# Earlier first products, and a reordered last stretch of the attention stage, in a decoder layer

## The edit

Five things are changed. Twenty-eight products of a tile of ones with itself, which nothing reads, stand ahead of TensorE's first transposes. The transpose of the first rows of maxima goes to the end of chunk 6, their copy and loads go ahead of chunk 7's other work, and the first three score tiles of unit 0 no longer wait for the last parts. From the unit after `LAST_ROWS` on, the score tiles rotate through four banks and not three, and all four of the next unit stand ahead of the present unit's `values`. The sums of magnitudes come first among the preparing products, the products for the keys third, and VectorE makes a ternary weight before and after the masked values, then the masked keys. `out_proj` of chunk 0 comes three units earlier, `t2` one.

```diff
+WARM_UP = 28
...
-TAIL_OUT = LAST_ROWS + 7
-TAIL_T2 = GROUPS * UNITS - 2
+TAIL_OUT = LAST_ROWS + 4
+TAIL_T2 = GROUPS * UNITS - 3
...
-ST_BANKS = 3
+ST_TAIL = 4 * (LAST_ROWS + 1)
+ST_BANK = [n % 3 if n < ST_TAIL else ((ST_TAIL % 3, (ST_TAIL + 1) % 3, (ST_TAIL + 2) % 3, 3)[(n - ST_TAIL) % 4])
+           for n in range(EXPS)]
+ST_BEFORE = {n: max(k for k in range(n - 4, n) if k >= 0 and ST_BANK[k] == ST_BANK[n])
+             for n in range(3, EXPS) if n != ST_TAIL + 3}
...
# SyncE
-                    if c == NCH - 1 and m == 1:
-                        m_rows(0, 0, 0)
...
             for c in range(2, NCH):
+                if c == NCH - 1:
+                    m_rows(0, 0, 0)
                 phase_a(c)
...
# ScalarE
             for c in range(NCH):
+                if c == NCH - 1:
+                    m_copy(0)
                 part1(c, 0)
...
                 part1(c, 1)
-                if c == NCH - 1:
-                    m_copy(0)
...
# VectorE
             dve.wait_ge(prep_mm, 1)
+            dve.tensor_scalar(thr[:, 0, :], ps[:, 5, 0:P:P // 2], 1.0 / (E * F), ABS_EPS, ALU.mult, ALU.add).then_inc(prep_done, 1)
...
+            t_split(0, w_fc, t_fc)
             for b in range(B):
                 dve.wait_ge(prep_mm, 2 + b // 2)
                 dve.tensor_tensor(v2b[:], ps[:, 6 + b // 2, (b % 2) * E:(b % 2 + 1) * E], b_v2[:],
...
+            t_split(1, w_p, t_p)
             dve.wait_ge(prep_mm, 4)
-            dve.tensor_scalar(thr[:, 0, :], ps[:, 5, 0:2], 1.0 / (E * F), ABS_EPS, ALU.mult, ALU.add).then_inc(prep_done, 1)
+            for m in range(KT):
+                src = ps[:, 5, m * B * CTX:(m + 1) * B * CTX].rearrange("p (b t) -> p b t", b=B)
+                for h in range(8):
+                    i = dve.tensor_scalar(kbd[:, :, (m * 8 + h) * CTX:(m * 8 + h + 1) * CTX], src, b_k2[:, m:m + 1], head_mask[:, h:h + 1],
+                                          ALU.add, ALU.mult)
...
             for k in range(2):
                 x1_half(0, k)
             x1_stats(0)
...
-                if i == 0:
-                    x1_apply(0)
-
+            x1_apply(0)
...
# TensorE
+                if c == NCH - 1 and half == 0:
+                    pe.wait_ge(m_copied, 1)
...
-                if c == NCH - 1:
-                    pe.wait_ge(v_copied, 2 * NCH)
-                    pe.wait_ge(m_split, 1)
-                    pe.transpose(ps[:, 2, 0:P], msp[:], ident[:]).then_inc(m_transposed, 1)
...
                 pair(6)
-
+                if c == NCH - 2:
+                    pe.wait_ge(v_copied, 2 * (NCH - 1))
+                    pe.wait_ge(m_split, 1)
+                    pe.transpose(ps[:, 2, 0:P], msp[:], ident[:]).then_inc(m_transposed, 1)
+
+            pe.wait_ge(const_set, 1)
+            for n in range(WARM_UP):
+                pe.matmul(ps[:, 7, 0:P], ones[:], ones[:], start=True, stop=True)
...
# prepare(n)
+                if n <= 1:
+                    if n == 0:
...
+                        pe.wait_ge(abs_summed, 4)
+                        for h in range(2):
+                            i = mm(ps[:, 5, 0:P].rearrange("p (i r) -> p i r", i=2), ones[:],
+                                   abs_sum[:, h, :, None].broadcast_to([P, 2, P // 2]), h, 2)
+                        i.then_inc(prep_mm, 1)
...
# scores(U, k)
-                if n >= ST_BANKS:
-                    pe.wait_ge(exp_done, n - ST_BANKS + 1)
+                if n in ST_BEFORE:
+                    pe.wait_ge(exp_done, ST_BEFORE[n] + 1)
+                elif n >= ST_TAIL:
+                    pe.wait_ge(max_reduced, TILES)
+                    pe.wait_ge(m_copied, HALVES)
...
+            pe.wait_ge(v_copied, 2 * NCH)
+            for k in range(3):
+                scores(0, k)
             pe.wait_ge(parts_ready, 4 * NCH)
             pe.wait_ge(max_reduced, EARLY_TILES)
-            for k in range(4):
-                scores(0, k)
+            scores(0, 3)
...
                 scores(U + 1, 2)
+                if U > LAST_ROWS:
+                    scores(U + 1, 3)
                 values(U)
-                if LAST_ROWS < U <= LAST_ROWS + 4:
+                if LAST_ROWS < U <= LAST_ROWS + 3:
                     prepare(U - LAST_ROWS - 1)
...
-                scores(U + 1, 3)
+                if U <= LAST_ROWS:
+                    scores(U + 1, 3)
```

More of the change, by code:

```diff
@@ L636, in exps @@
                     act.wait_ge(st_done, n + 1)
-                    act.activation(prob[:, U % 2, j // 2, j % 2, :], ps[:, n % ST_BANKS, :], ACT.Exp).then_inc(exp_done, 1)
+                    act.activation(prob[:, U % 2, j // 2, j % 2, :], ps[:, ST_BANK[n], :], ACT.Exp).then_inc(exp_done, 1)
             def abs_part(i):
@@ L979, in _, with t_split @@
             dve.wait_ge(prep_mm, 1)
[L980 to L985, removed]
+            dve.tensor_scalar(thr[:, 0, :], ps[:, 5, 0:P:P // 2], 1.0 / (E * F), ABS_EPS, ALU.mult, ALU.add).then_inc(prep_done, 1)
             n += 1
-            dve.tensor_scalar(b_q2[:], b_q2[:], float(D) ** -0.5, None, ALU.mult).then_inc(prep_done, 1)
+            dve.wait_ge(prep_done, n)
+            dve.tensor_scalar(thr[:, 1, :], thr[:, 0, :], 0.5, None, ALU.mult)
+            dve.tensor_scalar(thr[:, 2, :], thr[:, 0, :], -0.5, None, ALU.mult).then_inc(prep_done, 1)
             n += 1
+            dve.wait_ge(prep_done, n)
+            dve.wait_ge(f_weights, F_LOADS)
+            neg = Ks[0][:].rearrange("p a t -> p (a t)")
+            def t_split(i, w, ternary):
+                nonlocal n
+                wf = w[:].rearrange("p k n -> p (k n)")
+                dve.tensor_scalar(neg.bitcast(F32R), wf, thr[:, 2, i:i + 1], None, ALU.is_lt).then_inc(prep_done, 1)
+                n += 1
+                dve.wait_ge(prep_done, n)
+                dve.scalar_tensor_tensor(out=ternary[:].rearrange("p k n -> p (k n)").bitcast(F32R), in0=wf,
+                                         scalar=thr[:, 1, i:i + 1], in1=neg,
+                                         op0=ALU.is_gt, op1=ALU.subtract).then_inc(prep_done, 1)
+                n += 1
+                dve.wait_ge(prep_done, n)
+            t_split(0, w_fc, t_fc)
             for b in range(B):
@@ L1001, in _ @@
                 dve.wait_ge(prep_done, n)
+            t_split(1, w_p, t_p)
             dve.wait_ge(prep_mm, 4)
-            dve.tensor_scalar(thr[:, 0, :], ps[:, 5, 0:2], 1.0 / (E * F), ABS_EPS, ALU.mult, ALU.add).then_inc(prep_done, 1)
+            for m in range(KT):
[3 more added lines that the diff above has]
+                                          ALU.add, ALU.mult)
+            i.then_inc(prep_done, 1)
             n += 1
-            dve.wait_ge(prep_done, n)
-            dve.tensor_scalar(thr[:, 1, :], thr[:, 0, :], 0.5, None, ALU.mult)
-            dve.tensor_scalar(thr[:, 2, :], thr[:, 0, :], -0.5, None, ALU.mult).then_inc(prep_done, 1)
+            dve.tensor_scalar(b_q2[:], b_q2[:], float(D) ** -0.5, None, ALU.mult).then_inc(prep_done, 1)
             n += 1
-            dve.wait_ge(prep_done, n)
-            dve.wait_ge(f_weights, F_LOADS)
             for k in range(2):
@@ L1315, in prepare @@
             def prepare(n):
[L1316 to L1319, removed]
+                if n <= 1:
+                    if n == 0:
+                        pe.wait_ge(c_weights, C_LOADS)
+                        pe.wait_ge(max_reduced, TILES)
[5 more added lines that the diff above has]
+                        i.then_inc(prep_mm, 1)
+                    for b in (2 * n, 2 * n + 1):
+                        for k in range(KT):
+                            i = mm(ps[:, 6 + n, (b % 2) * E:(b % 2 + 1) * E],
+                                   ctx_dup[:, k, b, :, :].rearrange("p c t -> p (c t)"), w_v2[:, k, :], k, KT)
+                elif n == 2:
+                    pe.wait_ge(prep_done, 1)
                     for m in range(KT):
@@ L1323, in prepare @@
                                    w_k2[:, k, m * P:(m + 1) * P], ctx_dup[:, k, :, 0, :], k, KT)
[L1324 to L1329, removed]
+                else:
                     pe.wait_ge(prep_done, PREP_STEPS - 1)
@@ L1332, in prepare @@
                         i = mm(ps[:, 5, 0:E], lb[:, t, :], t_p[:, t, :], t, HT)
[L1333 to L1337, removed]
                 i.then_inc(prep_mm, 1)
@@ L1374, in scores @@
                     pe.wait_ge(m_loaded, 16 * HG * (U // KB + 1))
-                if n >= ST_BANKS:
-                    pe.wait_ge(exp_done, n - ST_BANKS + 1)
-                pe.matmul(ps[:, n % ST_BANKS, :], stack(Ks[g], j, ROWS, slice(kb * P, (kb + 1) * P)),
+                if n in ST_BEFORE:
+                    pe.wait_ge(exp_done, ST_BEFORE[n] + 1)
+                elif n >= ST_TAIL:
+                    pe.wait_ge(max_reduced, TILES)
+                    pe.wait_ge(m_copied, HALVES)
+                pe.matmul(ps[:, ST_BANK[n], :], stack(Ks[g], j, ROWS, slice(kb * P, (kb + 1) * P)),
```

(4 more changed lines are left out.)

## What the kernel has to compute

```python
x = x + _L0_attn_ref(_layernorm(x), W_qkv, b_qkv, W_out, b_out)        # x: (4, 1024, 256) f32
x = x + _L0_xattn_ref(_layernorm(x), ctx, ctx, Wq, bq, Wk, bk, Wv, bv, Wo, bo)   # ctx: (4, 64, 256)
x = x + _L0_ffn_ref(_layernorm(x), W_fc, ln_w, ln_b, W_proj)
...
# attention, 16 heads of 16
energy = jnp.einsum('bqhe,bkhe->bqhk', q, k)
attn = jax.nn.softmax(energy, axis=-1) / sqrt(E)
out = jnp.einsum('bihv,bvhd->bihd', attn, v).reshape(B, N, E) @ W_out + b_out
...
# feed-forward, both weights made ternary first
gamma = jnp.mean(jnp.abs(W)) + 1e-6
Wq = jnp.sign(W / gamma) * jnp.minimum(jnp.round(jnp.abs(W / gamma)), 1.0)
h = gelu(x @ absmean(W_fc).T); h = layernorm(h, ln_w, ln_b); y = h @ absmean(W_proj).T
```

## Baseline

| what | us |
|---|---|
| median of 3 runs (lowest to highest) | 1205.72 (1197.92 to 1207.96) |
| profiled execution, its own time | 1207.95 |
| its span | 1205.8 |
| TensorE busy, share of the span | 1156.3, 96% |
| VectorE busy, ScalarE busy | 1044.2 (87%), 862.9 (72%) |
| one exponential of 128x512 (L637), mean | 0.603 |
| first product of TensorE begins at | 10.07 |
| values of the first of the last 11 units end at | 781.26 |
| last values of the attention stage end at | 829.0 |
| VectorE, one weight's two comparisons (L1018, L1021) | 1.25 + 2.35 |
| VectorE, 13 masked keys (L983) | 5.96 |
| GpSimd, the two steps of the first chunk's rstd (L536, L538) | 1.15, 3.15 |

### One profiled run, no edit

The page is one execution under the profiler, slowest core; times in us unless marked ns, Lnnn a source line. Parts: engine busy times, 40 slices in busy tenths (PEclk is TensorE's granted clock), DMA queues, the critical chain, the costliest instruction groups (busy, mean ns, idle before and its releaser), DMA issues.

```text
span 1205.8 us, 18957 instructions
## 1 busy us (share of the span) xinstructions
PE 1156.3 (96%) x6476; PEld 591.3 (49%) x6476; DVE 1044.2 (87%) x1974; ACT 862.9 (72%) x1898; POOL 297.1 (25%) x403
## 2 busy tenths in 40 slices
PE   6989999999999999999999999998789999999997
PEld 4644333333333333333333333333458677777777
DVE  4688799999999999999999999755699899899786
ACT  4322588888888888888888888745587777778853
POOL 2224010110110011011101000012565465455331
PEclk9999899999999999999999999978999999999999
DMA  4878113661430332133034000022310211100001
GB/s 167 242 235 245 54 26 44 137 119 16 63 59 18 51 59 49 21 63 59 20 50 65 11 7 11 14 57 60 105 36 18 73 54 35 54 18 19 1 18 36
DMA packets 45920, 74.99 MB, mean 62 GB/s; under 512 B 10112, under 2 KB 23808, under 8 KB 45824
## 3 DMA queue, kind: packets, MB, share of 16 engines
q0 software_dynamic: 9648, 27.27, 13.2%
q1 hardware_dynamic: 36176, 46.50, 13.0%
HBM read 47.53 MB, written 25.69 MB: 61 GB/s over the span
## 4 chain that ended last, share of the span: by engine, by line
PE 82%; DVE 5%; ACT 4%; issue 4%; POOL 2%; DMA 1%; SPq 1%; DVEq 0%; POOLq 0%; ACTq 0%
PE ps L1377 22%; PE ps L1390 21%; PE ps L1235 15%; PE ps L1272 10%; PE ps L1557 4%; PE ps L1477 3%; PE ps L1542 2%; PE ps L1486 2%; ACT prob L637 2%; ACT ot L688 1%; PE ps L1496 1%; DVE xhat L1128 1%; DVE maxes L865 1%; PE ps L1420 1%; DMA Ks<-qk_scratch 1%
## 5 line engine op out<-in xcount | busy, mean ns | idle before, releaser
L872 DVE TENSOR_REDUCE maxes<-ps 128x1 f32<-128x512 f32 x968 | 607.5, 683 | 37.3 <-PE ps L1272 20.0
L637 ACT ACTIVATE prob<-ps 128x512 f32<-128x512 f32 x1024 | 532.1, 603 | 135.3 <-PE ps L1377 133.9
L1377 PE MATMUL ps<-Qs,Ks 50*128 50x512 f32 x1024 | 382.8, 457 | 9.9 <-ACT prob L637 5.4
L1377 PEld LDWEIGHTS ps<-Qs,Ks 50*128 50x128 f32 x1024 | 170.6, 187 | 324.3 <-ACT prob L637 305.1
L1272 PE MATMUL ps<-Ks,Qs 48*128 48x512 f32 x1024 | 320.5, 432 | 2.7 <-DVE maxes L865 2.6
L1390 PE MATMUL ps<-prob,V_all 128*32 128x512 f32 x2048 | 277.9, 615 | 0.7 <-ACT prob L637 0.7
L1272 PEld LDWEIGHTS ps<-Ks,Qs 48*128 48x128 f32 x1024 | 167.6, 187 | 45.5 <-DVE maxes L865 16.2
L346 POOL DMA_DIRECT2D Qs<-qk_scratch x90 | 44.5, 502 | 470.3 <-PE ps L1390 470.2
L709 ACT ACTIVATE pe_<-ps,nmx 128x64 f32<-128x64 f32 x512 | 109.7, 366 | 7.3 <-DVE nmx L1047 7.3
L555 POOL TENSOR_TENSOR pe_<-pe_,rsum 128x512 f32<-128x512 f32 x64 | 66.7, 1053 | 51.9 <-DVE rsum L1064 51.9
L1557 PE MATMUL ps<-t_p,fT 128*128 128x256 f32 x512 | 76.8, 293 | 0.0
(11 more groups left out here) (118 smaller groups left out, 1241.7 us busy)
## 6 DMA issues: line engine op xcount, KB each, us to landing
qk_scratch<-parts SPq DMA_DIRECT2D x32, 512.0 KB, 5.4
Qs<-qk_scratch POOLq DMA_DIRECT2D x90, 128.0 KB, 5.2
Ks<-qk_scratch POOLq DMA_DIRECT2D x90, 128.0 KB, 7.5
o_scratch<-ot SPq DMA_DIRECT2D x128, 32.0 KB
on_raw<-o_scratch SPq DMA_DIRECT2D x8, 512.0 KB
r_raw<-r_scratch SPq DMA_DIRECT2D x16, 256.0 KB
x_in<-in_x SPq DMA_DIRECT2D x8, 512.0 KB, 4.1
out<-xo SPq DMA_DIRECT2D x8, 512.0 KB, 2.8
```

The lines of the kernel that those rows point to most:

```text
L637: act.activation(prob[:, U % 2, j // 2, j % 2, :], ps[:, n % ST_BANKS, :], ACT.Exp).then_inc(exp_done, 1)
L872: dve.tensor_reduce(maxes[:, qc, j * BLK + blk, half:half + 1], ps[:, MAX_BANK["tile", t], :], AX.X, ALU.max).then_inc(max_reduced, 1)
L1377: pe.matmul(ps[:, n % ST_BANKS, :], stack(Ks[g], j, ROWS, slice(kb * P, (kb + 1) * P)), stack(Qs[g], j, ROWS, slice(qc * CH, (qc + 1) * CH ...
```

## On the chip

Faster: a run takes 0.62% less time than it did.

The changed kernel took 1194.41 us (median of 11 runs, 1189.89 to 1197.98), the kernel before 1201.92 us (11 runs, 1195.92 to 1207.96) on the same chip. The ratio is 0.9938, with a 95% interval of 0.9912 to 0.9964: a gain of some 7.5 us. Timed again on another chip, the same pair gave 1191.90 and 1204.06 us, a ratio of 0.9898 (0.9876 to 0.9919).

The account below looks back on a forecast made before the run. TensorE was taken to bound all three changed places. Start 3, passage 1.3, clock behind it 1.5 and tail 13, less 2 for returning half clock, gave 16.8 us saved: 1189 us, range 1180 to 1200.

Parts of the forecast that it names:

- The likeliest outcome by the prediction: Whole kernel: faster by over 1%, chance 0.68; within 1% had 0.28, slower by over 1% had 0.04.
- The sum for the tail: Attention stage's last eleven units plus 11.3 us extra products: 34.5 us from 781.3, ending near 816 not 829, gaining 13 us.
- the 2 us taken off for it: Tail of the attention stage: if the clock falls there again, some 5 us come back; 2 us were deducted.
- The products of ones: Kernel start: TensorE gets its full clock before the first real product, saving some 3.5 us, counted as 3.
- The passage: Before attention's first scores: three early score tiles fill TensorE's 2.08 us idle gap and exponentials start sooner, 1.3 us.
- 1.5 for the clock: Just behind the passage to the attention stage: the half clock that follows may stay away, counted at 1.5 us.
- VectorE's chain: Tail: comparisons, masked values and keys, sum, statistics end near 810 as `t2` is reached, hardly stopping it; no chance given.
- The strongest way to a slower kernel: Tail half clock adds 14 us, `t2` waits for VectorE, start's gain is lost: 1210 us; slower by over 1% had 0.04.

## Looking back

### Why the prediction was right and where it was wrong

The prediction was 1189 us, 16.8 us faster than before, with a range of 1180 to 1200. Measured were 1194.41 us against 1201.92, a gain of 7.5 us, and on another chip 1191.90 against 1204.06, a gain of 12.2. The direction and the range held; the gain was forecast about twice too large for the first and a third too large for the second. The likeliest outcome by the prediction, faster by over 1%, did not come in the first comparison (0.6%), and in the second only just (1.0%).

**The main cause of the gain is the tail of the attention stage.** With the tail changed alone the kernel took 1192.7 us against 1205.7 on the same chip, a ratio of 0.9890 (0.9861 to 0.9918). With the start and the passage changed alone (the products of ones, and the earlier first score tiles) it took 1200.2, a ratio of 0.9948. In the tail before, the fourth score tile waited for an exponential and the values for its own, so that a unit with a preparing product took 4.52 us, and TensorE ran at half clock for the 14 us from 797. With four banks and all score tiles ahead of the values that wait is gone; such a unit takes 3.58 us. The tail, from the begin of unit 244's values to the end of the last, shrank from 48.8 us to 34.6 at the full clock. Some 6.4 of these 14.2 us are the half clock (an estimate: 14 us at a mean of 0.54); the rest is the order of the work. Which of the tail's edits gives how much was not tried.

**The sum for the tail** (the larger of ScalarE's exponentials and TensorE's scores and values in each unit, plus the extra products) was 34.5 us, counted from the end of unit 244's values. From there it measured 33.5 us in each of the three profiles with the new tail and without products of ones, so the sum was 1 us too long. The half clock came back at its place in a second profile of the kernel before (800 to 813 us at 0.50) and is absent from the tail in those three profiles. So the 2 us taken off for it were not needed there: 11 us net were forecast for the tail, and alone it gave 13.0.

**The step that failed is that the parts were added as if they did not touch.** Measured alone on one chip, the tail gave 13.0 us and start and passage 5.6, for which 5.8 had been counted; that is 18.6 us, and the whole gave 7.5 and 12.2 in its two comparisons. The products of ones were counted at 3 us. Where they act, that was nearly right: chunk 4 begins at 60.2 us and not at 63.1 as in the kernel before, or at 62.2 to 62.6 as in the changed kernel without them. But the changed kernel is no faster with them than without: 1191.9 against 1188.8 us on one chip (ratios 0.9898 and 0.9877, whose intervals overlap, so that it is slower is not shown by the times alone). The prediction never asked what the output projection, moved three units ahead, would find. Its input `onT` hangs on a chain of its own: reciprocals written to DRAM, read back, multiplied by GpSimd. In the changed kernel TensorE waits 3.6 us for it, and the projection behind the wait runs at a clock of 0.57 for 4 us, 3.7 us for 2.0 us of work. Without the ones it waits 1.2 us, with no half clock. The tail is thereby 38.6 us and not 34.6, and more than the start's gain is spent.

The link is the instruction count. TensorE's instructions are fetched by DMA in blocks (52 packets, 0.85 MB on the page, so 16 KB each; the page's 6532 products and as many weight loads are 251 to a packet, which is why the queue is taken for TensorE's). With 56 products and 56 weight loads more, a fetch falls among the writes of the reciprocals, and their landing is waited for 2.5 to 2.9 us and not 1.2, in five profiles of five with 28 products against five of five without. That the packet does it, and not the products, a later write of reciprocals shows: without a packet in it the landing takes 2.5 to 2.6 us in nine profiles, four of them with the 28 products, and 3.9 in the one where a packet falls into it. In the tail `onT` then begins after VectorE's second comparison of the second weight has begun, and not during the first, and ends behind both; so of 1.4 us in the landing come 2.4 more in TensorE's wait. Products with as many instructions but 2 columns for 128 gave the same wait of 3.57 us in the tail. With the projection one unit later, and all 28 products kept, TensorE waited 0.62 us and the tail took 36.6; but the clock fell all the same, so what brings the half clock there is open. The Trainium skill, "Runtime: NRT & Kernel Launch", section "Instruction fetch mechanics", says that a sequencer fetches its next 16 KiB block of 256 instructions over a DMA queue of its own, and calls the cost of a boundary mostly hidden. The packets' size agrees with it; the cost was not hidden here, since SyncE's short writes met it. Why the packet delays the writes (the same DMA engine, or the memory behind it) was not tried.

**The passage** to the attention stage was counted at 1.3 us and 1.5 for the clock. From the end of the wait for the last parts to the first values it took 1.6 to 1.9 us in the seven profiles with the new order and 3.4 to 3.7 in the three with the old, which includes some half clock. The passage and the tail together, without the ones, took 1189.8 us, and the tail alone 1192.7 on the same chip; 2.9 us for 2.8 counted, but within the noise of the two. Of the seven profiles with the new passage the clock stayed up behind it in three (the changed kernel's first and both without ones) and fell in four, for some 3 to 20 us; with the old passage it fell in three of three. So half was a fair weight, but so few profiles do not settle how often it falls.

**The size of the half clock was taken from one execution.** The profile of before took 1207.95 us, at a mean clock of 0.984. In 17 runs of that kernel on one chip, the five with a clock of 0.992 or more took 1196.6 to 1199.9 us, the ten with 0.984 or less 1205.7 to 1210.5. One at 0.996 cannot have had the whole 14 us of half clock in the tail: its mean leaves some 10 us for all stretches together (an estimate, 0.004 x 2 x 1195). What half clock a change removes is therefore worth its full price only in some executions. That the first comparison gave 7.5 us and the second 12.2 fits this in part: five of the 11 executions of the kernel before took under 1200 us in the first, none of 11 in the second. The rest, and what makes a chip or a session differ, was not found. That the time fell inside the range owes something to its width: the loss in the tail and these executions were not in the sum.

**The rivals.** VectorE's chain was expected to end near 810, just as `t2` was reached. It ended at 801.7 in the changed kernel, and `t2` (the transposes of the first chunk) began at 806.4 without a wait for it. One reason is that GpSimd's two steps of rstd took 0.20 and 1.03 us in place of 1.15 and 3.15; before, VectorE's comparisons of the first weight ran at the same time, and now they do not. The strongest way to a slower kernel, half clock through most of the shorter tail, did not occur in any profile with the new tail; the longest such stretch was the projection's.

### What to carry to other kernels

Gains of separate edits add up only after each operand of a moved instruction has been followed to its source: here the projection, moved ahead by three units, met a DRAM round trip that nothing had waited for before. When a term of the sum is a stretch of half clock, profile the kernel twice and read the clocks of the other executions before pricing it. Filler instructions are not free even where the engine idles: compare kernels with and without them as a whole, and look at where the instruction fetches fall beside short transfers that something waits for.

### What was not expected of the hardware

- 28 products of 128x128 by 2 columns took 12.11 us, 216 ns for each of 56 records, and 28 of 128 columns only 7.90 to 8.85 us in four profiles. The narrow ones left the clock at half (the next eight products of 256 columns took 3.78 us), the wide ones had raised it (1.99 us).
- One instruction packet of 16 KB among three writes of 64 KB made their landing 1.3 to 1.7 us later, in five profiles of five; with no such packet the wait was 1.2 us each time. At a later single write of 64 KB the landing took 3.9 us with such a packet and 2.5 to 2.6 without, in nine profiles.
- GpSimd's product `onT` of 128x1024 takes 2.35 us with no such comparison in its way, and 2.73 to 4.28 us when it meets VectorE's comparisons of 128x2048 from memory to memory. It ends about 2.2 us after the comparison that it met, in the changed kernel at 788.96 after 786.76. The next comparison grows from 2.35 to 4.34 us when GpSimd was there first. VectorE's masked keys, which are read from PSUM, ran beside GpSimd unchanged (0.46 us each). The Trainium skill, "SBUF — State Buffer", section "Who interferes with whom", says that VectorE and GpSimd share one pair of SBUF ports and that it is held exclusively, not split. The trace agrees with it for the comparisons.
